# Last three turns of a pipelined conv, Fourier and feed-forward kernel: orders of their own, and one addition on GpSimd

**Profile.** How to read it: one execution, slowest core, us unless ns; L and a number is a source line. 1 busy time by engine, 2 the same in 40 slices (tenths; PEclk the granted TensorE clock), 3 DMA queues, 4 the chain that set the end, 5 groups by cost and what they waited for, 6 DMA issues and landing times.

```text
span 3807.0 us, 82893 instructions
## 1 busy us (share of the span) xinstructions
PE 3696.5 (97%) x21010; PEld 2695.4 (71%) x21010; DVE 2907.6 (76%) x9340; ACT 2465.8 (65%) x5250; POOL 1701.9 (45%) x2467
## 2 busy tenths in 40 slices
PE   6999989999999999999999999999999999999985
PEld 3555546777777777777777777777777777777773
DVE  2333345688888888888888888888888888888875
ACT  3444434577676776677777777677777777676764
POOL 3211113445554555555555544444454445554531
PEclk9999999999999999999999999999999999999996
DMA  7877754454455444444444444455554455555432
GB/s 174 207 182 193 180 156 115 131 142 136 138 138 142 138 133 129 133 134 130 137 135 133 137 135 133 136 139 139 138 141 136 137 142 140 140 140 140 128 110 59
DMA packets 397567, 533.54 MB, mean 140 GB/s; under 512 B 214241, under 2 KB 373954, under 8 KB 378146
## 3 DMA queue, kind: packets, MB, share of 16 engines
q1 hardware_dynamic: 381112, 508.28, 48.7%
q10 hardware_dynamic: 14348, 20.64, 2.5%
q0 software_dynamic: 2048, 3.92, 0.4%
HBM read 296.22 MB, written 236.50 MB: 140 GB/s over the span
## 4 chain that ended last, share of the span: by engine, by line
PE 66%; POOL 9%; issue 5%; DVE 4%; DMA 1%; ACT 0%; POOLq 0%; DVEq 0%; SPq 0%; ACTq 0%
PE psum L1167 13%; PE psum L1173 12%; PE psum L1210 8%; POOL h_norm L855 7%; PE psum L1198 5%; PE psum L1187 5%; PE psum L1239 5%; PE psum L1221 3%; PE psum L1262 3%; PE psum L1269 2%; PE psum L1232 2%; PE psum L1246 2%; PE psum L1220 2%; PE psum L1219 2%; PE psum L1179 2%
## 5 line engine op out<-in xcount | busy, mean ns | idle before, releaser
L827 POOL TENSOR_TENSOR scales<-planes,minus_half 112x4 f32<-112x4 f32 (+1 forms) x479 | 633.9, 1325 | 858.7 <-DVE planes L1010 798.8
L884 POOL TENSOR_TENSOR both<-plus,minus 128x224 f32<-128x224 f32 (+2 forms) x768 | 463.9, 625 | 739.8 <-DVE minus L1076 671.2
L1173 PE MATMUL psum<-hid,w_sb 128*96 128x448 f32 x1344 | 543.7, 540 | 0.1
L1167 PE MATMUL psum<-hn,w_sb 96*128 96x448 f32 x1344 | 539.9, 542 | 0.9 <-ACT hn L905 0.8
L920 ACT ACTIVATE hid<-psum,b_sb 128x448 f32<-128x448 f32 x672 | 411.2, 634 | 85.8 <-PE psum L1167 49.8
L539 DVE TENSOR_SCALAR conv_h<-c_psum,c_bias 112x448 f32<-112x448 f32 x192 | 198.9, 1037 | 346.2 <-PE c_psum L489 346.2
L855 POOL TENSOR_SCALAR h_norm<-planes,scales 112x96 f32<-112x96 f32 x868 | 455.8, 538 | 0.4 <-PE psum L1160 0.3
L489 PE MATMUL c_psum<-c_xt,c_toeplitz 128*112 128x448 f32 x1152 | 455.9, 538 | 0.0
L938 ACT ACTIVATE uw<-psum,spec 128x224 f32<-128x224 f32 (+2 forms) x768 | 360.0, 523 | 136.5 <-PE psum L1210 133.8
L1210 PEld LDWEIGHTS psum<-inner_dft,conv_h 112*128 112x128 f32 x2816 | 367.8, 193 | 60.1 <-issue 50.4
L1167 PEld LDWEIGHTS psum<-hn,w_sb 96*128 96x128 f32 x1344 | 250.6, 190 | 197.8 <-issue 169.5
(11 more groups left out here) (127 smaller groups left out, 6898.6 us busy)
## 6 DMA issues: line engine op xcount, KB each, us to landing
outer_spectrum<-outer SPq DMA_DIRECT2D x224, 336.0 KB
conv_h<-outer_spectrum SPq DMA_DIRECT2D x32, 1764.0 KB, 10.9
planes<-x SPq DMA_DIRECT2D x96, 392.0 KB, 10.5
h_tokens<-conv_h SPq DMA_DIRECT2D x24, 1568.0 KB, 7.3
planes<-x SPq DMA_DIRECT2D x32, 1176.0 KB, 7.4
residual_stream<-t SPq DMA_DIRECT2D x224, 168.0 KB, 2.2
inner_inverse<-unmixed SPq DMA_DIRECT2D x224, 168.0 KB, 2.2
t_old<-residual_stream SPq DMA_DIRECT2D x224, 168.0 KB, 2.6
```

The lines of the kernel that those rows point to most:

```text
L827: nc.gpsimd.tensor_tensor(scales[which][:, at:at + w], su[:, :, 5], minus_half[:, 0:w], ALU.pow).then_inc(ready.sem, 1)
L884: last = nc.gpsimd.tensor_tensor(both[:, g % 2, kind, 0:w, k * PT // 2:(k + 1) * PT // 2], half(plus), half(minus), ALU.subtract if k else ...
L1167: pe.matmul(bank("M1", c, m, CW, 128), w1_sb[:, m * 128:(m + 1) * 128], hn[:, c * CW:(c + 1) * CW], start=True, stop=True).then_inc(m1_mad ...
L1173: last = pe.matmul(dst, w2_sb[:, m, :], hid[:, c % 2, m, :], start=(m == 0), stop=(m == KF - 1))
```

**Timings so far.**

- device time, median of 3 (lowest to highest): 3805.96 us (3805.72 to 3806.62)
- profiled execution: its own time, its span: 3808.83 us, 3807.0 us
- mean granted TensorE clock: 0.985 of full
- TensorE matmuls busy: 3696.5 us, 97%
- VectorE, ScalarE, GpSimd busy: 76%, 65%, 45%
- chain that ended last: TensorE, GpSimd, VectorE: 66%, 9%, 4%

**Task.**

```python
x = conv_block(x)          # depthwise 7x7, layer norm, gelu MLP 96-384-96, scale, + x
t = to_tokens(x)
# Fourier layer on layer_norm(t)
h = relu(bn1(einsum('bnc,hc->bnh', ln(t), w1)))
X = fft(h, axis=1, norm='ortho')
xr = relu(X.real * rd - X.imag * idg + rb)
xi = relu(X.imag * rd + X.real * idg + ib)
t = t + bn2(einsum('bnh,ch->bnc', ifft(xr + 1j * xi, axis=1, norm='ortho').real, w2))
# feed-forward: q_mul rounds to 5 exponent and 2 mantissa bits, q_acc to 5 and 10
h = relu(q_acc(q_acc(q_mul(ln(t)) @ q_mul(W1).T) + q_mul(b1)))
t = t + q_acc(q_acc(q_mul(h) @ q_mul(W2).T) + q_mul(b2))
```

**Modification.** Each of the last three turns gets a table of its own with the places of its steps and the shifts of each engine; the other turns keep theirs. In "end", VectorE adds the bias to the product (y16) and goes on; the addition of the residual t2 into the result is done by GpSimd, which waits for the biased product.

```diff
--- before.py
+++ after.py
@@ -134,17 +134,55 @@
     "pe": {},
 }
 
-
-def stages(p1, p2, p3, next_):
+TAIL = {
+    "last": (
+        {"M1": (-26.905, 14.72), "M2": (-8.372, 15.048), "T": (4.577, 14.395),
+         "W1": (16.922, 14.049), "A": (43.573, 14.178), "B": (13.354, 4.734),
+         "W": (33.472, 8.315), "IB": (41.531, 8.262), "AP": (-11.736, 12.98),
+         "S2": (-5.134, 13.044), "N2": (-23.183, 12.228), "T2": (11.899, 12.229),
+         "F1": (15.199, 12.364), "G": (32.681, 15.068), "F2": (23.892, 17.756),
+         "FETCH": (-230.578, 14.105), "FETCH NEXT": (239.498, 1.707)},
+        {"act": {"F2": 7.105, "T2": 6.724, "B": 9.692, "IB": 5.658, "A": 7.813, "S2": 8.044,
+                 "W": 7.18, "F1": 6.863, "M1": 7.416, "N2": 36.979},
+         "dve": {"B": 5.141, "M2": 2.208, "T": 1.629, "F2": 4.051, "S2": 4.713, "G": -12.217,
+                 "W1": 0.915, "AP": -0.334},
+         "pool": {"B": 45.419, "T": 37.092, "S2": 39.369},
+         "sp": {"M2": 72.645, "IB": 65.662, "A": 65.276, "FETCH": -110.12,
+                 "FETCH NEXT": -104.466}}),
+    "after": (
+        {"B": (7.45, 5.691), "W": (31.238, 8.385), "IB": (38.524, 8.307),
+         "AP": (-7.727, 12.557), "S2": (-6.412, 13.493), "N2": (-12.771, 12.573),
+         "T2": (11.784, 12.62), "F1": (15.906, 12.828), "G": (29.667, 15.656),
+         "F2": (25.989, 17.714), "FETCH": (-341.7, 10.199), "FETCH NEXT": (245.424, 7.941)},
+        {"act": {"F2": 6.14, "T2": 6.066, "B": 6.496, "IB": 6.243, "S2": 5.067, "W": 7.682,
+                 "F1": 6.063, "N2": 25.101},
+         "dve": {"B": 5.594, "F2": 7.792, "S2": 4.34, "G": -7.181, "AP": 2.192},
+         "pool": {"B": 14.597, "S2": 14.28},
+         "sp": {"IB": 85.164, "FETCH": -336.148, "FETCH NEXT": -55.444}}),
+    "end": (
+        {"AP": (-79.658, 12.414), "S2": (-73.634, 12.836), "N2": (-83.022, 12.824),
+         "T2": (-56.884, 13.764), "F1": (-53.688, 14.555), "G": (-38.151, 14.117),
+         "F2": (-43.895, 16.572), "FETCH": (-329.774, 0.714)},
+        {"act": {"F2": 5.612, "T2": 3.138, "S2": 5.145, "F1": 5.228, "N2": 28.403},
+         "dve": {"F2": 5.576, "S2": 4.66, "G": -8.387, "AP": 0.804},
+         "pool": {"S2": -23.673, "F2": -21.5},
+         "sp": {"FETCH": -273.727}}),
+}
+
+
+def stages(p1, p2, p3, next_, places=None, shifts=LATER):
 
     parts = {1: p1, 2: p2, 3: p3, "next": next_, "fetch": p3, "fetch next": p2}
 
     def order(later):
-        steps = [(first + c * apart + later.get(name, 0), name, c) for part, wanted in parts.items() if wanted
-                 for name, (first, apart, count) in STAGES[part].items() for c in range(count)]
+        steps = []
+        for part, wanted in parts.items():
+            for name, (first, apart, count) in STAGES[part].items() if wanted else ():
+                first, apart = places[name] if places else (first, apart)
+                steps += [(first + c * apart + later.get(name, 0), name, c) for c in range(count)]
         return [(name, c) for _, name, c in sorted(steps)]
 
-    return {engine: order(later) for engine, later in LATER.items()}
+    return {engine: order(shifts.get(engine, {})) for engine in LATER}
 
 
 PART1 = ("first", "second", "steady", "last")
@@ -693,9 +731,9 @@
             "first": (stages(True, False, False, True), ["start"]),
             "second": (stages(True, True, False, True), ["first"]),
             "steady": (stages(True, True, True, True), ["second", "steady"]),
-            "last": (stages(True, True, True, False), ["steady"]),
-            "after": (stages(False, True, True, False), ["last"]),
-            "end": (stages(False, False, True, False), ["after"]),
+            "last": (stages(True, True, True, False, *TAIL["last"]), ["steady"]),
+            "after": (stages(False, True, True, False, *TAIL["after"]), ["last"]),
+            "end": (stages(False, False, True, False, *TAIL["end"]), ["after"]),
         }
         orders = {kind: order for kind, (order, earlier) in kinds.items()}
         plans = {kind: banks(order["pe"], [orders[e]["pe"] for e in earlier], emptied)
@@ -856,6 +894,14 @@
                                 h_norm[:, c % 3, j, :].rearrange("p (k c) -> p k c", c=CC), h[:, :, q, :],
                                 sums[0][:, q, 3:4], scales[0][:, q:q + 1], ALU.add, ALU.mult)
                         last.then_inc(h_normed.sem, 1)
+                    if name == "F2" and kind == "end":
+                        pool.wait_ge(yb_done.sem, yb_done.at(n, c))
+                        if c == 0:
+                            pool.wait_ge(out_stored.sem, out_stored.at(n - 1))
+                        nc.gpsimd.tensor_tensor(
+                            result[:, :].rearrange("c (p q) -> c q p", q=NQ)[:, CH * c:CH * c + CH, :],
+                            t2[:, c % 4, :].rearrange("c (q p) -> c q p", q=CH),
+                            y16[:, :].rearrange("c (q p) -> c q p", q=CH), ALU.add).then_inc(result_done.sem, 1)
                     if name == "T":
                         pool.wait_ge(ln1_seen.sem, ln1_seen.at(n, c))
 
@@ -1110,6 +1156,8 @@
                         dve.wait_ge(y16_done.sem, y16_done.at(n, c))
                         v = y16[:, :]
                         nc.vector.tensor_scalar(v, v, fb2_q[:, 0:1], None, ALU.add).then_inc(yb_done.sem, 1)
+                        if kind == "end":
+                            continue
                         dve.wait_ge(yb_done.sem, yb_done.at(n, c))
                         if c == 0:
```

**Effect.** New time over old: 0.9985, so close to no change.

The kernel with the change takes 3801.64 us, the median of 16 runs (3797.51 to 3806.32); the kernel before took 3806.39 us beside it (16 runs). The ratio is 0.9985, 95% interval [0.9978, 0.9992]: 3 to 8.4 us less, 0.15% at the middle. The first phase and the steady turns run as before, and in the two profiled executions everything from the reload at 3565 us on got 7.3 us shorter (234.51 to 227.20 us), within that interval.

A forecast was written before the change was run, and what follows sets the result against it. The prediction took the last three turns to be bound by hand-overs, with no next image to hide behind. Terms 4 + 2 + 4 - 1 = 9 us off 3805.96 gave 3797 us, range 3788 to 3805.

The forecast's parts named there:

- 2 us from "last": Third turn from the end: transform work moves behind the last inverse block into the 5.04 us reload wait, 2 us off.
- 4 us from "after": Turn before the last: combining spectrum before last chunk's deviations, feed-forward work filling the reload wait, takes 4 us off.
- 4 us from "end": Very last turn: outer inverse ahead of waiting transposes, VectorE without 0.97 us adds; 0.5 to 1 us per chunk, 4 us.
- under 1 us back for the slower addition: Very last turn: GpSimd's add, about 1.25 us, lies on the end only behind the last chunk, under 1 us with hand-over.
- likeliest case: Whole kernel: faster by over 0.2%, chance 0.52; within 0.2% had 0.40, slower 0.08.
- The strongest case against a gain: Last turns: GpSimd holds deviations behind adds, transform work delays spectrum reload, 1.5 us in some five chunks; 3814 us; slower 0.08.

**Why the forecast of a gain was right in direction and too large in size.**

A turn's span is counted here from one issue of the reload, the transfer that brings the inverse transform's rows back from DRAM, to the next, and in "end" to the last store; each span is of one execution. The forecast was 9 us less, a sum of four terms: 2 us from "last", 4 us from "after", 4 us from "end", and under 1 us back for the slower addition. Measured were 4.75 us between the medians, 3 to 8.4 us by the interval, and 7.3 us in the tail of the profiled executions. The forecast range held the time; its likeliest case, over 0.2% faster, was not met at the middle of the interval, 0.15%. By terms the tail gave 0.4 + 3.6 + 7.0 - 3.7 = 7.3 us. That this is near 9 owes something to luck, as misses cancelled: the order of "end" gave 3 us more than forecast, "last" 1.6 us less, and the addition cost 2.7 us more. The tail is 234.5 us long and not the 215 us that the forecast named; no term hangs on that.

**The main cause.** The gain is made by the orders of the last two turns. The order of "after" alone takes its span from 73.65 to 70.01 us, and the order of "end" alone, with the addition left on VectorE, takes its span from 64.13 to 57.16 us; both repeat closely (64.20 and 64.54 us with the old order of "end" in other kernels, 57.14 us with the new). With the addition on GpSimd 3.7 us of this are lost again: "end" takes 60.83 us with the whole change and 57.14 us with all its orders and VectorE adding. The place of one addition in GpSimd's order makes 2.3 us of the 3.7.

**"last": forecast 2 us, measured none beyond the repeats.** This step failed: 96.73 us became 96.36 us, and the old order alone gave 96.55 to 97.04 us. It said that transform work put into the 5.04 us reload wait comes off the time. The wait fell to 3.86 us and the next turn's first matmul still started at 3669.3 us. A wait for a transfer ends with the transfer, and the transfer was issued at the same time (3662.17 us for 3662.18). The work that filled the wait also feeds the other transfer, the spectrum's, which was issued 1.2 us later (3672.36 us for 3671.18). With the old order of "last" and the new one of "after", "after" took 70.01 us all the same.

**"after": forecast 4 us, measured 3.6 us; the mechanism was named in part.** It said that GpSimd holds up the last spectrum combination (the sums and differences that GpSimd makes of VectorE's plus and minus) by the last chunk's deviation, a step of the layer norm. With only that swapped on VectorE and GpSimd, "after" took 71.77 us, about half of the gain. TensorE's first matmul behind the combination then came 3.1 us earlier but the last full inverse block only 1.7 us, for the last chunk's transposes stood ahead of it, and TensorE stood idle 2.09 us until the layer norm's rows were done. The rest came with the whole new order of "after", in which TensorE has that block ahead of the last chunk's feed-forward matmuls; that this one step makes it was not run by itself. The forecast also meant to fill the wait for the last reload with feed-forward work: one more product stands behind the last inverse block, but the wait was 4.24 us before and 3.77 us after, so this gave little.

**"end": forecast 4 us, the order alone 7.0 us; right in kind, too small.** It said that the outer inverse runs ahead of the transposes that wait for a layer norm. So it does. In the kernel before, the transposes (L1253) wait and the outer inverse comes behind them, at 3771.16 us; after, the outer inverse (L1287) of that chunk comes first and the transposes (L1301) wait behind it:

```profile
3770.79 0.58 PE L1253 MATMUL psum<-ident_q,xn 112*96 112x112 fp8e5 x4 [1.47 <-issue]
```

```profile
3765.55 0.93 PE L1287 MATMUL psum<-outer_inv,back 115*96 115x112 f32 x8
...
3767.80 0.37 PE L1301 MATMUL psum<-ident_q,xn 112*96 112x112 fp8e5 x4 [1.32 <-issue]
```

With the new order and VectorE adding, the residuals (VectorE's addition of the outer inverse to the old t) of chunks 3 to 6 came 4.8 us apart, where they came 6.4 us apart before: 1.6 us for each chunk. The forecast counted half a microsecond to one. The second part missed is behind the last chunk: in the kernel before, the last store came 10.9 us behind its transposes, and with the order of "end" alone 9.1 us behind them, as two feed-forward products are left over for the end and not three.

TensorE's granted clock was higher too. From 22 to 38 us behind the reload it was 0.50 before, which is the level of 1.2 GHz, and 0.83 and 0.89 in the two kernels with the new order and VectorE adding, most of the stretch at 2.4 GHz. The clock by itself is not the gain: with the old order of "end" (the run that only swapped two steps of "after") it was 0.71 in that stretch, and "end" still took 64.20 us. And the order by itself gains: over the first 28 us of "end" the clock was 0.50 before and 0.51 with the order of "end" alone, and the fifth outer inverse came 27.3 us behind the reload for 28.9 us. The stretch behind the last transposes got its 1.8 us shorter at a clock that was no higher, 0.50 for 0.66. How the other 3.6 us divide between the order and the clock is not shown.

**The addition on GpSimd: forecast under 1 us, measured 3.7 us.** This is the step of the forecast that cost most. It said that the addition counts only behind the last chunk. The addition itself was shorter than forecast, 1.04 us for 1.25. But each engine runs its steps in the order that the kernel fixes, and GpSimd's has the addition of chunk 2 behind the deviation of chunk 5: the product was ready at 3770.55 us, the addition ran at 3774.66 us, and VectorE's residual of chunk 6, which reuses the buffer that the addition reads, waited 2.6 us for it. TensorE waited 3.06 us for that residual, and everything behind it came later. With that one addition moved ahead of the deviation "end" took 58.54 us, 2.3 us less. Half of the other 1.4 us to the kernel with VectorE's additions was there before the first addition, and lies at a higher granted clock in that one execution (a feed-forward product and transposes took 0.74 and 0.36 us in place of 1.33 and 0.58); the other half is not settled.

```profile
3775.83 0.62 DVE L1133 TENSOR_TENSOR t<-psum,t_old 96x448 f32<-96x448 f32 x1 [2.58 <-POOL result L901]
...
3776.60 0.86 PE L1294 MATMUL psum<-ident,t 96*112 96x96 f32 x4 [3.06 <-DVE t L1133]
```

The other half of the step, that VectorE gains by losing the additions, is worth little: with the addition on GpSimd and all orders as before, "end" took 62.69 us, 1.4 us less, and the tail as a whole was as long as before. The clock was higher in that run too, 0.77 for 0.50 in the stretch above, so not even the 1.4 us are shown to be VectorE's.

**The strongest case against a gain** was that GpSimd, in order, holds deviations behind additions, and that later transform work delays the transfer of the spectrum, 1.5 us in each of five chunks. It took the right engine and the right reason, but the wait ran the other way, an addition behind a deviation, and that wait cost 2.3 us of a gain of 10.6 (3.6 + 7.0), not all of it. The spectrum's transfer was issued 1.2 us later, once, and no loss by it is shown.

The Trainium skill ("GPSIMD Engine Reference", its opening) holds VectorE to be about twice as fast as GpSimd at ordinary elementwise arithmetic. This trace does not agree for this addition, one operand of 16 bits and a strided result: 1.04 us on GpSimd, 0.97 us on VectorE. The part of the cost that is explained, 2.3 us, came of the order and not of the engine's speed.

**What to carry to other kernels.**

A step moved to another engine stands in that engine's order: look at what stands ahead of it there, and at which buffer is not free until it is done, before counting its length. Before counting work that is put into a wait for a transfer as time gained, look whether the transfer's issue moves: here it did not, and neither did the matmul that waited. When one part of a change helps and another costs, the total hides both: here a run with the addition left on VectorE had "end" at 57.14 us where the whole change had 60.83.

**What the hardware showed that was not expected.**

GpSimd made a 96 x 448 addition of a 32-bit and a 16-bit operand into a strided 32-bit result in 1.04 us; VectorE takes 0.97 us.

The granted clock of the drain is not the same from kernel to kernel even where "end" is. Over the stretch from 22 to 38 us behind the last reload it was 0.50, 0.50 and 0.71 in three kernels with the old order of "end", 0.77 with that order and GpSimd adding, 0.75 and 0.73 with the new order and GpSimd adding, and 0.83 and 0.89 with the new order and VectorE adding. Each is a single execution; whether it is the order that raises the clock is not shown. The two lines are that stretch in the kernel before and in the one with the order of "end" alone (stretch, us, then busy us and instructions of TensorE's matmuls, its weight loads, VectorE, ScalarE and GpSimd, granted clock, transfer share, GB/s):

```profile
3757.83:3773.83 16.00, 13.05 (x59) 9.04 (x57) 10.57 (x42) 9.56 (x24) 3.84 (x5) 0.50 0.04 11
```

```profile
3757.68:3773.68 16.00, 11.55 (x74) 8.24 (x74) 13.09 (x45) 10.95 (x26) 4.34 (x6) 0.83 0.04 13
```

TensorE has more instructions in less busy time (74 for 59, 11.55 us for 13.05): eight outer-inverse matmuls took 0.93 us at the higher level, 2.4 GHz (at 3767.81 us of that kernel), and 1.77 us at the lower (at 3771.16 us of the one before).
